# Edge loop of a graph attention layer: the chain of a chunk's maxima placed one pair of steps earlier

**Trace summary.** The page is one execution under the profiler, slowest core; times in us unless marked ns, Lnnn a source line. Parts: engine busy times, 40 slices in busy tenths (PEclk is TensorE's granted clock), DMA queues, the critical chain, the costliest instruction groups (busy, mean ns, idle before and its releaser), DMA issues. The chain is left out here.

```text
span 4478.5 us, 104277 instructions
## 1 busy us (share of the span) xinstructions
PE 4160.7 (93%) x19602; PEld 3442.6 (77%) x19603; DVE 3700.3 (83%) x8323; ACT 2956.0 (66%) x10407; POOL 2772.0 (62%) x2804
## 2 busy tenths in 40 slices
PE   7989999999999999969899999999999999569993
PEld 4558888888888888846688888888888888469993
DVE  5549999999999999945599999999999999644343
ACT  1227788888888888841178887887887888634231
POOL 1028777777777777600287777777777777244465
PEclk9999999999999999989999999999999999679997
DMA  4548777777777777635587777777777777343344
GB/s 134 156 145 239 218 225 225 214 227 220 216 222 223 220 224 226 200 105 165 179 234 227 225 224 211 223 222 212 220 224 212 225 224 211 126 153 98 97 141 121
DMA packets 577383, 874.82 MB, mean 195 GB/s; under 512 B 110389, under 2 KB 442229, under 8 KB 576598
## 3 DMA queue, kind: packets, MB, share of 16 engines
q0 software_dynamic: 150656, 488.11, 37.3%
q1 hardware_dynamic: 383536, 331.31, 25.5%
q10 hardware_dynamic: 42534, 48.33, 3.4%
HBM read 782.54 MB, written 84.87 MB: 194 GB/s over the span
## 5 line engine op out<-in xcount | busy, mean ns | idle before, releaser
L958 POOL DMA_INDIRECT edge_kv<-kvD,edge_ix x1760 | 1742.8, 990 | 730.3 <-issue 451.1
L1005 ACT ACTIVATE edge_w<-edge_vj,edge_ex 128x64 f32<-128x64 f32 x7040 | 1857.7, 335 | 371.0 <-PE edge_pa L1046 367.3
L1023 PE MATMUL edge_ps<-edge_We,edge_ea 112*128 112x256 f32 x7040 | 1838.5, 383 | 47.3 <-DMA edge_ea<-ea_t_dram 20.5
L1023 PEld LDWEIGHTS edge_ps<-edge_We,edge_ea 112*128 112x128 f32 x7040 | 1325.2, 190 | 287.8 <-issue 50.9
L1046 PE MATMUL edge_pa<-edge_w,edge_oh 128*128 128x260 f32 x3520 | 1090.2, 392 | 58.8 <-DVE acc L1080 33.1
L1027 PE MATMUL edge_ps<-acc,edge_oht 128*128 x3520 | 1055.9, 381 | 0.5 <-ACT edge_oht L973 0.5
L1080 DVE TENSOR_TENSOR acc<-acc,edge_pa 128x260 f32 x1760 | 729.0, 414 | 102.1 <-PE edge_pa L1046 57.5
L1046 PEld LDWEIGHTS edge_pa<-edge_w,edge_oh 128*128 128x128 f32 x3520 | 631.9, 190 | 222.6 <-issue 74.1
L1027 PEld LDWEIGHTS edge_ps<-acc,edge_oht 128*128 128x128 f32 x3520 | 674.1, 192 | 95.5 <-issue 1.2
L1126 DVE TENSOR_TENSOR edge_kj<-edge_kv,edge_ps 128x512 f32<-128x512 f32 x880 | 597.8, 679 | 46.1 <-PE edge_ps L1027 31.3
L1158 DVE TENSOR_TENSOR edge_prod<-edge_kj,edge_ps 128x512 f32<-128x512 f32 x880 | 596.9, 678 | 0.0
(11 more groups left out here) (265 smaller groups left out, 3806.4 us busy)
## 6 DMA issues: line engine op xcount, KB each, us to landing
edge_ea<-ea_t_dram SPq DMA_DIRECT2D x1760, 112.0 KB
edge_kb<-relD SPq DMA_DIRECT2D x178, 160.0 KB
edge_kv<-kvD,edge_ix POOLq DMA_INDIRECT x1760
ffn_xr<-xsD SPq DMA_DIRECT2D x112, 128.0 KB, 2.1
ysD<-ffn_yo SPq DMA_DIRECT2D x112, 128.0 KB, 2.1
kvD<-open_kvs ACTq DMA_DIRECT2D x49, 256.0 KB, 2.2
kvD<-mid_kvs ACTq DMA_DIRECT2D x49, 256.0 KB, 2.5
edge_pen<-penD SPq DMA_DIRECT2D x352, 32.0 KB
```

The source lines that it names most:

```text
L958: nc.gpsimd.indirect_dma_start(out=kv[:, j % HT, :], out_offset=None, in_=g.kvD, in_offset=bass.IndirectOffsetOnAxis(ap=ix[:, h, j % HT:j ...
L1005: nc.scalar.activation(w[:, j % 4, h * CA:h * CA + C], vj[:, slot, h * C:(h + 1) * C], ACT.Copy, scale=ex[:, x, h, k:k + 1])
L1023: nc.tensor.matmul(ps[:, j % 4, 0:D], ea[:, j % HT, k, :], We[:, k, :], start=(k == 0), stop=(k == 1))
```

**Timings so far.**

- median of 3 runs: 4479.76 us (4478.6 to 4482.13)
- profiled execution: its time, its span: 4480.35 us, 4478.5 us
- PE, PEld (weight loads) busy: 4160.7 us (93%), 3442.6 us (77%)
- DVE (VectorE) busy: 3700.3 us (83%)
- ACT (ScalarE) busy: 2956.0 us (66%)
- POOL (GpSimd) busy: 2772.0 us (62%)
- loads of edge_ea, one per step: 1760

**Reference program.**

```python
def _tconv(x, src, dst, edge_attr, Wq, bq, Wk, bk, Wv, bv, We, Ws, bs):
    n = x.shape[0]
    q = (x @ Wq + bq).reshape(n, H, C)          # H = 4 heads, C = 64
    k = (x @ Wk + bk).reshape(n, H, C)
    v = (x @ Wv + bv).reshape(n, H, C)
    e = (edge_attr @ We).reshape(-1, H, C)      # 194 -> 256
    kj = k[src] + e
    vj = v[src] + e
    logits = jnp.einsum('ehc,ehc->eh', q[dst], kj) / np.sqrt(C)
    m = jax.lax.stop_gradient(jax.ops.segment_max(logits, dst, num_segments=n))
    ex = jnp.exp(logits - m[dst])
    denom = jax.ops.segment_sum(ex, dst, num_segments=n)
    a = ex / (denom[dst] + 1e-16)
    agg = jax.ops.segment_sum(vj * a[:, :, None], dst, num_segments=n)
    return agg.reshape(n, H * C) + x @ Ws + bs
```

**Change tried.** The transpose of the finished chunk's logits stands in TensorE's step 4 instead of 5. Every VectorE operation of the chain moves to the pair before: the first scans from the end of pair 2 to the end of pair 1, and so on to the last three (`Df`, `dl`, `Ym`) from pair 5 to pair 4. Within its pair each keeps its place. TensorE's step 13, ScalarE's step 15 and VectorE's pair 8 are as before.

```diff
                     if closed(c):
-                        if j == 5:
+                        if j == 4:
                             pe.wait_ge(s_red, c * HT)
                             nc.tensor.transpose(MT, Lc[:, 1 - p, :, :].rearrange("p h s -> p (h s)"), g.ident[:, :]).then_inc(s_mt, 1)
...
-                    if q == 3 and closed(c):
+                    if q == 2 and closed(c):
                         step(2)
                         nc.vector.transpose(TT[:, :], FB[:, 112:144]).then_inc(s_m, 1)
...
-                    if q == 5 and closed(c):
+                    if q == 4 and closed(c):
                         step(11)
                         nc.vector.tensor_tensor(Df[:, :], MT, B2[:, :], ALU.subtract).then_inc(s_D, 1)
                         nc.vector.scalar_tensor_tensor(out=dl[:, :], in0=GX[:, 15:16], scalar=B2[:, 0:1], in1=B2[:, 0:1],
                                                        op0=ALU.min, op1=ALU.subtract).then_inc(s_m, 1)
-                    if q == 3 and closed(c):
+                    if q == 2 and closed(c):
                         step(4)
...
-                    if q == 5 and closed(c):
+                    if q == 4 and closed(c):
                         step(12)
                         nc.vector.tensor_scalar(Ym[:, :], mask4[:, :], dl[:, 0:1], None, ALU.mult).then_inc(s_Y, 1)
...
-                    if q == 3 and closed(c):
+                    if q == 2 and closed(c):
                         step(6)
                         nc.vector.tensor_copy(R[:, :], X[:, T:T + 1]).then_inc(s_m, 1)
...
-                    if q == 4 and closed(c):
+                    if q == 3 and closed(c):
                         step(8)
                         nc.vector.tensor_tensor_scan(F2[:, :], pen[:, o, 0, :], MT, GX[:, 15:16], ALU.add, ALU.max).then_inc(s_m, 1)
...
-                    if q == 4 and closed(c):
+                    if q == 3 and closed(c):
                         step(10)
                         nc.vector.tensor_tensor_scan(B2[:, rev], pen[:, o, 1, rev], F2[:, rev], GY[:, 16:17], ALU.add, ALU.max).then_inc(s_m, 1)
                     if closed(c):
-                        if q == 2:
+                        if q == 1:
                             dve.wait_ge(s_mt, c)
```

**After the run.** Run time went up by 7.6%.

The kernel became slower: 4822.19 us median (4817.59 to 4828.62) against 4482.2 us for the kernel before on the same chip, a ratio of 1.0761 (95% interval 1.075 to 1.0773). That is 340 us, 3.9 us for each of the 88 chunks. The forecast was 65 us and the same side.

The account below looks back on a forecast made before the run. The TensorE-VectorE loop through edge_ps's four banks bounds the kernel: 35.8 - 3.05 (VectorE) + 3.9 (TensorE) = 36.65 us a chunk, 0.85 longer; about 80 chunks at 0.8 us give 65 us: 4545 us, range 4510 to 4562.

Parts of the forecast that it names:

- the same side: Whole kernel: the change makes it slower, 4545 us; chances slower 0.86, same 0.11, faster 0.03.
- VectorE's operations keep their lengths: VectorE's chain in its new place: unstated assumption; durations read from the trace before are used unchanged in the new loop.
- the change removes no work: Edge loop: no work goes away; the chain's operations only come to stand ahead of pair 4's product.
- its price for VectorE's part of the loop: VectorE, first addition to product's end: 22.0 us over pair 5, less one plain pair, 3.05 us, over pair 4.
- The closed loop: TensorE and VectorE coupled by edge_ps's four banks: 35.8 us a chunk before, 36.65 us after, 0.85 us longer.
- the way to the other side named in the forecast: TensorE not on the path, VectorE's unchanged work sets the time: 4480 us, or 4470 us; chance of same 0.11.
- the transpose's step costs nothing: TensorE's transpose, started at step 4: costs nothing and gains nothing.

**Why the direction was right and the size wrong by a factor of five.**

**The main cause was not in the forecast.** The change moved a short VectorE scan (X, 20 columns, both tensor inputs in SBUF) to a moment at which GpSimd runs two operations back to back (2.33 and 1.05 us), and the scan was held until both had ended: 2.71 us on average instead of 0.45, 198.5 us over 88 chunks. With the scan's second input placed in PSUM and no instruction moved, the changed kernel fell from 4822 to 4622.37 us, 200 of the 340 us, while the same edit to the kernel before gave 6 us. In the changed kernel 76 of the 88 scans took more than 2.5 us, and all of these ended less than 0.07 us behind GpSimd's second operation. The reverse also holds: with the chain left where it was and GpSimd's operation moved one step later, across the scan, the kernel went from 4480 to 4558.6 us.

This agrees with the Trainium skill, "SBUF — State Buffer", section "Who interferes with whom": "A DVE instruction with two SBUF inputs contends with a GpSimd instruction that reads SBUF". The traces agree: 3.06 us for the scan of two SBUF tensors under GpSimd, and 0.41 us, its usual length, for a scan of 128 columns with one input in PSUM under the same GpSimd operation.

**The step that failed was that VectorE's operations keep their lengths.** The forecast said that the change removes no work, and took it that it adds none; its price for VectorE's part of the loop, from a chunk's first addition to the end of pair 4's product, was 22.0 - 3.05 = 18.95 us. In the changed kernel that part took 22.4 us (median). The forecast took every duration of the chain from where it stood and carried it to the new place. Those lengths were right only there: in the timeline before, GpSimd's copy ended at 1229.02 us and the scan began at 1229.09. Moving the scan 3 us earlier against VectorE's pairs put it inside. The order of GpSimd's stream follows VectorE's vj operations, so the meeting came in most chunks (median 3.06 us over 86 scans). The rows to read before the forecast were GpSimd's. VectorE's one-hot operation, also of two SBUF tensors, gave a hint: 1.48 us as a rule and 2.54 us in the chunk at 1255.42.

**The closed loop was right.** TensorE writes each step into one of four PSUM banks and may reuse a bank only when VectorE has made the product that reads it, so the two engines form a loop. It was said that the loop over pair 4's product and TensorE's step 12 would replace the one over pair 5's product and step 14, and take 36.65 us where that took 35.8. With the second input of the scan and the first of dl (a VectorE operation of one column) both in PSUM and the chain in its new place, chunk starts lay 36.78 us apart (median), TensorE stopped at step 12, and the kernel took 4536.88 us against 4474.72 for its control, the kernel before with the same two tensors in PSUM: 62 us, forecast as 65. TensorE is thus really on the path, and the way to the other side named in the forecast (VectorE alone sets the time) falls. That 62 and 65 lie so close is in part luck, since one more collision was left in the 62: the chain's last operation (Ym, 4 columns) was held by GpSimd's copy and took 54.5 us against 23.2 in the control. It mostly filled a wait that VectorE has there anyway; where Ym was not held the chunk took 36.69 us, so the hold is worth an estimated 6 us, and the loop of 36.65 us stands. With only the chain's last three operations put back into pair 5, the kernel with the scan's input in PSUM took 4473.36 us, level with its control at 4474.34, so the forecast that the transpose's step costs nothing holds as well.

**The rest.** From the changed kernel downwards the runs give 200 us (scan), 85.5 us (dl, 4622.37 to 4536.88) and 62 us (loop), less the 7 us that the operands in PSUM save anyway: the 340 us. The shares of the middle term depend on the order of removal: in the changed kernel itself dl was only 24 us longer than before (42.8 against 18.7), and it grew to 108.8 us once the scan no longer delayed the pairs. So in the changed kernel some 55 us (340 less 198.5, 24 and 62) lie neither in these two operations nor in the loop. VectorE's idle time shows them: it stood idle for 151.8 us before kj there (its first addition of a pair) and for 97.9 us in the kernel with both tensors in PSUM. By the trace TensorE's clock makes up most of it. Of 74 chunks with a held scan, 25 stood at a granted clock of 1.00 throughout and took 40.1 us (median), 29 had a mean of about 0.96 and took 40.4, and 20 had about 0.92 and took 41.7. That makes 29 times 0.3 and 20 times 1.6 us, some 40 us. This is an estimate from rows; no run set the clock apart, and the remaining 15 us stay open.

**What to carry to other kernels.**

A duration read from a trace belongs to its neighbours in time: before moving a VectorE operation with two SBUF inputs, lay GpSimd's rows over the new place, in both directions, and if they meet, put one input into PSUM. Then look at the new trace again, at short operations too: here each removal brought the next meeting, dl and then Ym, which has only one tensor and one column as inputs, both in SBUF. Where two engines are coupled by a ring of buffers, write the loop of each ring slot as one sum over both engines (VectorE from its first wait to the release, TensorE from the release to that wait); work moved ahead of a release lengthens the loop of an earlier slot even if both engines' totals stay the same. And check a move in parts: here the chain could go one pair earlier up to its last three operations at no cost.

**What the runs showed that was not expected.**

- A waiting VectorE instruction did not get in between two GpSimd instructions. The scan of 1236.81 us was issued in the first, and ended only behind the second (1238.76 + 1.05 = 1239.81; the scan's end 1239.87).
- Taking one collision away made another: dl's mean rose from 0.49 to 1.24 us when the scan's input went to PSUM, as the pairs shifted against GpSimd's copy.
- The held scan goes with a lower clock of TensorE. The windows of the changed kernel around one such hold (span and length, busy us of PE, PEld, DVE, ACT and POOL, then the granted clock, DMA share, GB/s):

```profile
1189.00:1196.00 7.00, 6.97 (x33) 5.77 (x32) 6.94 (x14) 4.94 (x23) 6.08 (x5) 1.00 0.78 209
1196.00:1199.50 3.50, 0.66 (x4) 0.26 (x3) 3.50 (x8) 0.64 (x4) 2.04 (x2) 0.94 0.76 219
1199.50:1205.60 6.10, 6.10 (x14) 4.85 (x15) 5.21 (x11) 2.33 (x10) 4.34 (x5) 0.50 0.50 141
```

TensorE had stood idle for 2.84 us behind the held scan, and for the next 6 us the granted clock was 0.50, the 1.2 GHz level; a step's four matmuls of L1023 took 1.91 us in place of 1.03. The chunk in which this fell lasted 41.75 us from one-hot to one-hot (1188.63 to 1230.38). It was no exception, and no certainty either: of the 76 held scans 46 had such a fall within 6 us of their start and 30 had not, with TensorE idle for 2.5 to 2.9 us behind each kind (2.85 us at 1241.27 us, without a fall). Over the whole execution TensorE was at the lower level for 545 us in the changed kernel, for 304 us in the kernel before, and for 331 us in the changed kernel with the scan's input in PSUM. Over the whole span the granted clock was 0.944, 0.966 and 0.964.
